# Three elementwise steps of a decoder layer moved from VectorE to GpSimd, with a new order on all engines

**Trace summary.** The page is one execution under the profiler, slowest core; times in us unless marked ns, Lnnn a source line. Parts: engine busy times, 40 slices in busy tenths (PEclk is TensorE's granted clock), DMA queues, the critical chain, the costliest instruction groups (busy, mean ns, idle before and its releaser), DMA issues.

```text
span 296.4 us, 9353 instructions
## 1 busy us (share of the span) xinstructions
PE 272.2 (92%) x3727; PEld 216.9 (73%) x3744; DVE 251.6 (85%) x696; ACT 214.4 (72%) x469; POOL 164.7 (56%) x279
## 2 busy tenths in 40 slices
PE   6899986999999999999999998999999999998835
PEld 6787675787777777787786877786878768666524
DVE  2489996897999989596988998988898898999991
ACT  2376694869588986967787788787687777785543
POOL 7248779789665746555365473817465385611200
PEclk9999998999999999999999999999999999999998
DMA  6970100000100100020101010001010000000001
GB/s 223 404 314 22 39 20 0 20 20 2 38 21 2 54 20 22 17 56 18 39 2 35 4 38 2 20 20 38 2 37 2 25 15 3 18 3 20 18 20 35
DMA packets 8682, 12.66 MB, mean 43 GB/s; under 512 B 1088, under 2 KB 7232, under 8 KB 8384
## 3 DMA queue, kind: packets, MB, share of 16 engines
q1 hardware_dynamic: 7344, 10.10, 9.9%
q10 hardware_dynamic: 1296, 1.98, 1.9%
HBM read 9.97 MB, written 2.10 MB: 41 GB/s over the span
## 4 chain that ended last, share of the span: by engine, by line
PE 46%; DVE 31%; ACT 9%; issue 7%; POOL 6%; POOLq 0%; DVEq 0%
PE psum L669 12%; PE psum L675 11%; PE psum L681 7%; PE psum L715 4%; PE psum L723 3%; PE psum L697 3%; PE psum L729 3%; DVE negmax L1070 2%; DVE hmax L1232 2%; DVE wabs L1033 2%; ACT hr L588 2%; PE psum L707 2%; DVE hh L1222 2%; DVE hh L1207 1%; DVE x L1151 1%
## 5 line engine op out<-in xcount | busy, mean ns | idle before, releaser
L723 PE MATMUL psum<-wgu_q,xqT 128*128 128x512 bf16 x111 | 28.2, 379 | 2.5 <-issue 0.5
L588 ACT ACTIVATE hr<-hh,codedc,hsc 128x1024 f32<-128x1024 f32 x16 | 19.9, 1245 | 8.2 <-DVE hsc L1257 8.2
L350 POOL TENSOR_SCALAR probB<-expB,hi_all 128x1024 f32<-128x1024 f32 x16 | 18.9, 1181 | 10.6 <-ACT expB L562 10.5
L355 POOL TENSOR_SCALAR vepsD<-mvD 128x1 f32<-128x1 f32 x16 | 6.5, 406 | 29.3 <-DVE mvD L1138 29.1
L1070 DVE TENSOR_REDUCE negmax<-psum 128x16 f32<-128x1024 f32 x16 | 19.4, 1212 | 3.7 <-PE psum L697 3.6
L312 POOL TENSOR_TENSOR fold<-probA 128x256 f32<-128x256 f32 x16 | 11.8, 738 | 16.4 <-ACT probA L488 16.4
L715 PEld LDWEIGHTS psum<-vB,probB 128*64 128x64 f32 x512 | 16.5, 139 | 5.9 <-issue 4.2
L715 PE MATMUL psum<-vB,probB 128*64 128x34 f32 x512 | 18.3, 227 | 2.7 <-issue 2.5
L593 ACT ACTIVATE hT<-psum 128x1024 bf16<-128x1024 int16 x16 | 16.3, 1021 | 5.7 <-PE psum L681 5.6
L723 PEld LDWEIGHTS psum<-wgu_q,xqT 128*128 128x128 bf16 x128 | 11.4, 98 | 12.3 <-ACT xqT L573 0.9
L328 POOL TENSOR_TENSOR probN<-probA,rsumA 128x512 f32<-128x512 f32 x16 | 16.7, 1041 | 6.7 <-DVE rsumA L1092 6.5
(11 more groups left out here) (156 smaller groups left out, 869.3 us busy)
## 6 DMA issues: line engine op xcount, KB each, us to landing
xin<-in_xs SPq DMA_DIRECT2D x16, 128.0 KB, 2.1
wgu_f<-in_wgu SPq DMA_DIRECT2D x1, 2048.0 KB, 13.8
out<-fin SPq DMA_DIRECT2D x16, 128.0 KB, 1.7
ctx_sb<-in_ctxT SPq DMA_DIRECT2D x13, 128.0 KB, 2.0
wdn_f<-in_wdn SPq DMA_DIRECT2D x1, 1024.0 KB, 15.5
vectors_sb<-in_vectors ACTq DMA_DIRECT2D x1, 514.5 KB, 7.9
wk<-in_wk SPq DMA_DIRECT2D x2, 256.0 KB, 5.4
wv<-in_wv ACTq DMA_DIRECT2D x2, 256.0 KB, 5.9
```

The source lines that it names most:

```text
L350: pool.tensor_scalar(probB(n)[:], expB(n)[:], hi_all[:, n:n + 1], E_LO, ALU.min, ALU.max)\
L588: act.activation(hr(n)[:], hh(n)[:], ACT.Identity, bias=codedc[:], scale=hsc(n)[:, 2:3])\
L723: last = pe.matmul(bank(k), x[:, c, :], wgu_q[:, c, f0:f0 + HALF], start=(c == 0), stop=(c == CC - 1))
```

**Old kernel.**

| | before |
|---|---|
| median of three runs | 299.45 us (298.6 to 300.34) |
| the profiled execution's own time | 298.17 us |
| its span | 296.4 us |
| TensorE busy | 272.2 us (92%) |
| VectorE busy | 251.6 us (85%), 696 instructions |
| ScalarE busy | 214.4 us (72%) |
| GpSimd busy | 164.7 us (56%), 279 instructions |
| chain that ended last | TensorE 46%, VectorE 31%, ScalarE 9%, issue 7%, GpSimd 6% |

**Task.**

```python
x = x + attn(layernorm(x))                     # causal, 16 heads of 16, softmax
x = x + xattn(layernorm(x), ctx, mask)         # delta = LN(rs * (probs @ v @ Wo.T + bo)) * gamma + beta
x = x + ffn(layernorm(x))

def quant_act(x):
    scale = 127.0 / clip(max(abs(x), axis=-1), EPS)
    return clip(round(x * scale), -128, 127) / scale
def ffn(x):
    a, b = split(quant_act(x) @ quant_weight(w_gate_up).T)
    return quant_act(silu(a) * b) @ quant_weight(w_down).T
```

**Modification.** Four steps, each on 128 x 256 values and done once for each of the 16 tiles, move from VectorE to GpSimd with the same operands: `do_xnA` and `do_xnB` (the norms ahead of both attentions), `do_xcC` (centring of the MLP's input) and `do_xr` (its scaling and rounding). The lists of steps of all engines and the tables of PSUM banks are new; some waits are dropped or added to fit the new order, and the fill products in TensorE's list have other counts. The arithmetic and the number of useful products are the same.

```diff
@@ GpSimd
+            def do_xnA(n):
+                pool.wait_ge(sems["rstdA"], n + 1)
+                if n >= 2:
+                    pool.wait_ge(sems["xn_t_A"], n - 1)
+                pool.tensor_scalar(xnA(n)[:], xin(n)[:], mvA(n)[:, 0:1], rstdA(n)[:], ALU.subtract, ALU.mult)\
+                    .then_inc(sems["xnA_ready"], 1)
...
+            def do_xnB(n):
+                pool.wait_ge(sems["rstdB"], n + 1)
+                pool.tensor_scalar(xnB(n)[:], x1(n)[:], mvB(n)[:, 0:1], rstdB(n)[:], ALU.subtract, ALU.mult)\
+                    .then_inc(sems["xnB_ready"], 1)
...
+            def do_xcC(n):
+                pool.wait_ge(sems["mvC"], n + 1)
+                pool.tensor_scalar(xcC(n)[:], x2(n)[:], mvC(n)[:, 0:1], None, ALU.subtract)\
+                    .then_inc(sems["xcC_ready"], 1)
+
+            def do_xr(n):
+                pool.wait_ge(sems["xmul_ready"], n + 1)
+                pool.tensor_scalar(xrC(n)[:], xcC(n)[:], sx(n)[:, 1:2], CODED, ALU.mult, ALU.add)\
+                    .then_inc(sems["xr_ready"], 1)
...
@@ VectorE: the same four steps taken out
-            def do_xnA(n):
-                dve.wait_ge(sems["rstdA"], n + 1)
-                if n >= 2:
-                    dve.wait_ge(sems["xn_t_A"], n - 1)
-                dve.tensor_scalar(xnA(n)[:], xin(n)[:], mvA(n)[:, 0:1], rstdA(n)[:], ALU.subtract, ALU.mult)\
-                    .then_inc(sems["xnA_ready"], 1)
...
@@ TensorE, end of its list
-            hold_clock(10, 4)
-            do_h_t(12); do_o_t_B(15); do_down(12); pe.wait_ge(sems["h1_done"], 14); do_yB(15)
-            hold_clock(46, 7)
-            do_xq_t(14); do_h_t(13); do_up1(14); do_up0(14); do_down(13); do_xq_t(15); do_up0(15)
-            pe.wait_ge(sems["fin_ready"], 14); do_up1(15); pe.wait_ge(sems["h1_done"], 16); do_h_t(14)
+            hold_clock(14, 7)
+            do_o_t_B(15); do_down(12); do_yB(15)
+            hold_clock(70, 7)
+            do_xq_t(14); do_h_t(13); do_up0(14); do_up1(14); do_down(13); do_xq_t(15)
+            pe.wait_ge(sems["h0_done"], 15); do_up1(15); pe.wait_ge(sems["fin_ready"], 14); do_up0(15)
+            hold_clock(69, 7)
+            pe.wait_ge(sems["h1_done"], 16); do_h_t(14)
             hold_clock(15, 7)
...
```

More of the change, by code:

```diff
@@ L53 @@
[L53 to L59, removed]
@@ L66 @@
[L66 to L70, removed]
+XT_A = (0, 1, 3, 2, 2, 1, 6, 5, 0, 2, 6, 0, 5, 3, 7, 0)
+QK_1 = (2, 1, 3, 2, 1, 1, 7, 5, 7, 7, 1, 7, 2, 3, 4, 4)
+V_1 = (0, 0, 1, 2, 4, 5, 7, 2, 4, 3, 5, 4, 6, 2, 0, 6)
+SC_A = tuple(score_set(*k) for k in ((4, 1), (4, 1), (4, 1), (4, 1), (4, 1), (1, 1), (2, 1), (3, 1), (4, 1), (0, 1), (0, 1), (4, 1), (0, 1), (0, 1), (0, 1), (2, 1)))
+PT_0 = (1, 0, 3, 5, 7, 7, 3, 2, 7, 3, 6, 5, 6, 1, 5, 6)
@@ new lines @@
+PT_1 = (3, 3, 2, 1, 7, 0, 6, 2, 4, 2, 5, 4, 5, 1, 4, 1)
+PV_A = (3, 3, 2, 7, 1, 7, 6, 2, 4, 3, 5, 2, 6, 1, 6, 1)
+Y_A = (3, 3, 1, 7, 1, 7, 6, 2, 4, 3, 7, 4, 6, 1, 6, 1)
+XT_B = (0, 3, 6, 7, 0, 1, 1, 0, 7, 2, 5, 0, 0, 4, 5, 7)
+Q_2 = (0, 3, 6, 7, 0, 1, 1, 0, 7, 4, 5, 5, 0, 4, 5, 7)
+K_2 = (0, 1, 0, 3, 3, 1, 3, 4, 4, 3, 7, 7, 4, 6, 7, 4)
+V_2 = (1, 3, 5, 6, 6, 0, 7, 7, 6, 0, 6, 7, 5, 0, 2, 1)
+SC_B = tuple(score_set(*k) for k in ((4, 1), (0, 1), (1, 1), (2, 1), (3, 1), (4, 1), (4, 1), (0, 1), (0, 1), (0, 1), (0, 1), (0, 1), (0, 1), (1, 1), (3, 1), (4, 1)))
@@ new lines @@
+PV_B = (2, 0, 0, 1, 2, 0, 3, 7, 4, 5, 7, 7, 5, 6, 2, 4)
+OT_B = (2, 0, 0, 2, 2, 2, 3, 7, 3, 4, 7, 7, 5, 6, 2, 4)
+Y_B = (7, 6, 0, 3, 3, 2, 3, 1, 3, 4, 7, 7, 5, 2, 2, 4)
+XQT = (5, 2, 6, 1, 0, 4, 7, 3, 5, 2, 7, 2, 1, 0, 4, 3)
+UP_0 = ((1, 2), (7, 1), (6, 5), (1, 3), (2, 6), (4, 5), (6, 7), (6, 7), (6, 5), (7, 6), (7, 0), (6, 5), (3, 4), (3, 0), (4, 2), (6, 4))
+UP_1 = ((0, 6), (2, 4), (1, 0), (5, 7), (4, 5), (6, 0), (0, 1), (4, 5), (4, 7), (0, 1), (1, 2), (2, 0), (1, 0), (2, 5), (5, 0), (3, 2))
@@ L73, in decoder_layer @@
+H_T = (6, 0, 5, 3, 6, 1, 1, 6, 7, 0, 7, 3, 6, 6, 2, 3)
+DOWN = (6, 4, 5, 3, 6, 7, 5, 6, 7, 0, 7, 3, 6, 6, 2, 3)
+W_SUM = 2
+BV_T = 0
+BV_Y = 0
 def decoder_layer(nc, xs, ctxT, mask, wq1, wk1, wv1, wo1, wq2, wk2, wv2, wo2, vectors, wgu, wdn,
@@ L373, in _ @@
             first_zeros()
+            second_ones()
+            do_vepsA(0); do_rstdA(0); do_xnA(0)
             causal_mask()
[L375 to L379, removed]
@@ new lines, in _ @@
+            do_rstdA(3); do_rstdA(4); do_xnA(3); do_xnA(4); do_fold32_1(0); do_vepsA(5); do_rstdA(5)
+            do_fold32_0(0); do_fold16_0(0); do_fold16_1(0); do_xnA(5); do_probN0(0); do_probN1(0); do_fold32_1(1)
+            do_fold16_1(1); do_fold32_0(1); do_fold16_0(1); do_probN0(1); do_x1b(0); do_vepsB(0); do_rstdB(0)
+            do_xnB(0); do_probN1(1); do_vepsA(6); do_fold32_1(2); do_fold16_1(2); do_rstdA(6); do_xnA(6)
+            do_fold32_1(3); do_fold32_0(2); do_fold16_0(2); do_fold32_0(3); do_fold16_0(3); do_probN0(2)
@@ new lines, in _ @@
+            do_x1b(1); do_probN1(2); do_vepsB(1); do_rstdB(1); do_xnB(1); do_fold16_1(3); do_clip(0); do_vepsA(7)
+            do_rstdA(7); do_xnA(7); do_probN0(3); do_probN1(3); do_vepsB(2); do_rstdB(2); do_xnB(2)
+            do_fold32_1(4); do_fold16_1(4); do_vepsA(8); do_vepsD(0); do_rstdD(0); do_rstdA(8); do_clip(1)
+            do_x1b(2); do_xcC(0); do_vepsC(0); do_rstdC(0); do_xnA(8); do_vepsB(3); do_rstdB(3); do_clip(2)
+            do_xr(0); do_xnB(3); do_vepsA(9); do_fold32_0(4); do_fold16_0(4); do_rstdA(9); do_xnA(9); do_probN1(4)
@@ new lines, in _ @@
+            do_vepsD(5); do_rstdD(5); do_fold16_1(8); do_rstdA(13); do_x1b(7); do_probN0(8); do_probN1(8)
+            do_vepsC(5); do_rstdC(5); do_vepsD(6); do_rstdD(6); do_xcC(5); do_xnA(13); do_fold32_0(9)
+            do_fold16_0(9); do_clip(7); do_fold32_1(9); do_fold16_1(9); do_xr(5); do_vepsC(6); do_x1b(8)
+            do_vepsB(8); do_rstdB(8); do_xnB(8); do_probN1(9); do_probN0(9); do_rstdC(6); do_fold32_1(10)
+            do_fold16_1(10); do_fold32_0(10); do_fold16_0(10); do_vepsD(7); do_rstdD(7); do_xcC(6); do_vepsA(14)
@@ new lines, in _ @@
+            do_rstdA(14); do_xnA(14); do_x1b(9); do_vepsB(9); do_rstdB(9); do_xnB(9); do_probN0(10); do_probN1(10)
+            do_fold32_1(11); do_fold16_1(11); do_fold32_0(11); do_fold16_0(11); do_vepsA(15); do_xr(6)
+            do_rstdA(15); do_xnA(15); do_probN0(11); do_probN1(11); do_vepsC(7); do_xcC(7); do_rstdC(7)
+            do_clip(8); do_vepsB(10); do_rstdB(10); do_xnB(10); do_xr(7); do_vepsB(11); do_rstdB(11); do_xnB(11)
+            do_vepsD(8); do_rstdD(8); do_x1b(10); do_vepsC(8); do_rstdC(8); do_xcC(8); do_clip(9); do_xr(8)
@@ new lines, in _ @@
+            do_xcC(10); do_probN1(14); do_probN0(14); do_vepsB(13); do_rstdB(13); do_xnB(13); do_x1b(13)
+            do_fold32_1(15); do_clip(12); do_fold16_1(15); do_xr(10); do_xcC(11); do_fold32_0(15); do_fold16_0(15)
+            do_vepsC(11); do_rstdC(11); do_probN0(15); do_vepsB(14); do_rstdB(14); do_xnB(14); do_clip(13)
+            do_probN1(15); do_vepsD(12); do_rstdD(12); do_xr(11); do_x1b(14); do_xcC(12); do_vepsC(12)
+            do_rstdC(12); do_vepsD(13); do_rstdD(13); do_xr(12); do_vepsB(15); do_rstdB(15); do_xnB(15)
@@ L415, in _ @@
+            do_x1b(15); do_clip(14); do_xcC(13); do_vepsC(13); do_rstdC(13); do_xr(13); do_clip(15); do_vepsD(14)
+            do_rstdD(14); do_xcC(14); do_vepsC(14); do_rstdC(14); do_vepsD(15); do_rstdD(15); do_xr(14)
+            do_xcC(15); do_vepsC(15); do_rstdC(15); do_xr(15)
         @block.scalar
@@ L486, in do_expA1 @@
             def do_expA1(n):
+                if n >= 2:
+                    act.wait_ge(sems["probN1_ready"], n - 1)
                 act.wait_ge(sems["sub1_done"], n + 1)
@@ new lines, in _ @@
+            do_kT0(4); do_oTB(3); do_kT1(4); do_qbd11(4); do_qbd10(4); do_qbd01(4); do_qbd00(4); do_tanh0(1)
+            do_xqT(2); do_tanh1(1); do_pT1(5); do_tanh0(2); do_pT0(5); do_tanh1(2); do_oTA(5); do_v1_10(7)
+            do_v1_11(7); do_v1_01(7); do_v1_00(7); do_expB(4); do_hr(1); do_xnT_A(9); do_v2_b(5); do_v2_a(5)
+            do_hr(2); do_hT(1); do_xnT_B(5); do_oTB(4); do_expA0(7); do_kbd0(9); do_qT(9); do_expA1(7)
+            do_qbd11(5); do_qbd10(5); do_qbd01(5); do_qbd00(5); do_kbd1(9); do_hT(2); do_pT0(6); do_pT1(6)
@@ new lines, in _ @@
+            do_xqT(3); do_v2_b(6); do_v2_a(6); do_oTA(6); do_tanh0(3); do_tanh1(3); do_v1_10(8); do_v1_01(8)
+            do_pT0(7); do_v1_11(8); do_xnT_A(10); do_v1_00(8); do_kT0(5); do_kT1(5); do_pT1(7); do_kT0(6)
+            do_kT1(6); do_expB(5); do_xnT_B(6); do_hr(3); do_v1_11(9); do_v1_01(9); do_v1_10(9); do_v1_00(9)
+            do_oTA(7); do_qbd11(6); do_qbd00(6); do_qbd10(6); do_qbd01(6); do_expA0(8); do_expA1(8); do_hT(3)
+            do_oTB(5); do_expB(6); do_xqT(4); do_xnT_B(7); do_tanh1(4); do_qbd01(7); do_qbd10(7); do_qbd11(7)
@@ new lines, in _ @@
+            do_qbd10(12); do_qbd00(12); do_qbd01(12); do_v1_10(15); do_v1_01(15); do_xqT(9); do_expA1(15)
+            do_pT1(14); do_expA0(15); do_expB(12); do_tanh0(9); do_xnT_B(13); do_pT0(14); do_tanh1(9)
```

(123 more changed lines are left out.)

491 lines of the change are left out of this document (155 added, 336 removed).

**Estimate beforehand.** The prediction took TensorE to bound most of the kernel, with VectorE close behind and first in the tail. Its terms, -3.5 + 1 - 2 = -4.5 us, took 299.45 to about 295 us, range 287 to 302.

**After the run.** New time over old: 1.0252, so slower.

The change makes the kernel slower: 307.64 us, median of four runs (304.76 to 310.26), where the kernel before takes 299.02 beside it (298.12 to 300.34); the ratio is 1.0252, with a 95% interval of 1.0206 to 1.0299. Among the four executions the time goes, by and large, with TensorE's mean granted clock: 304.76 us at 0.993, 306.14 at 0.983, 309.15 at 0.971 and 310.26 at 0.972. Four steps were moved, not the three of the title.

A forecast was written before the change was run, and what follows sets the result against it.

The forecast's parts named there:

- What bounds the kernel: Whole kernel: TensorE bounds most, busy 29.93 of 30 us between 50 and 80 us; VectorE leads in the tail, 19.35 of 20.
- Relief of VectorE: Whole kernel: 64 operations leave VectorE, 31.8 us of its 251.6, paying in full only in the tail and TensorE's scattered gaps.
- The cost on GpSimd: Whole kernel: each moved operation estimated at 450 ns on GpSimd, which gains about 29 us on 164.7.
- GpSimd can carry it over the whole span: Whole kernel: GpSimd, busy 164.7 us before, has room across the run for about 29 us of added work.
- -3.5 us in the tail: Tail: centring and rounding of about the last four tiles, (537 + 376) ns each, leave crowded VectorE, saving about 3.5 us.
- +1 for hand-overs: Last tile: added hand-overs between engines and possibly slower moved steps give back about 1 us.
- -2 in the middle: Middle of the kernel: the new order recovers 2 us of TensorE's small idle time.
- The rival: Between 50 and 80 us: 8 us of added operations saturate GpSimd, TensorE waits, about 304 us; slower had chance 0.26.

**Why the prediction was wrong.**

It forecast 295 us, faster, and the kernel takes 307.64, slower by 2.5% (1.0206 to 1.0299). The main cause is that the moved operations take 63.2 us on GpSimd and not the 29 that were reckoned. With three of them rewritten in a form that takes 478 ns each (which leaves parts of the norms out of the result), and nothing else changed, the same kernel takes 293.25 us.

- What bounds the kernel: TensorE, with VectorE close behind and VectorE first in the tail. That was right for the kernel before, where TensorE had 46% of the chain that ended last. In the changed kernel GpSimd and VectorE have 31% each and TensorE 20%.
- Relief of VectorE, 31.8 us: right in the main. Its busy time fell by 25.9 us, from 251.6 to 225.7.
- The cost on GpSimd: this is the step that failed. One operation on 128 x 256 values was put at 450 ns, from a clip of 1024 columns that takes 1181 ns and an addition of two tiles that takes 736. That treats every single-input operation alike. The two norms (subtract a column, multiply by a column) take 1237 and 1239 ns, the centring (subtract alone) 943, and only the rounding (multiply, add) 482. Three of the four lie above the upper bound of the estimate, 740 ns. The Trainium skill, GPSIMD Engine Reference, section "4.1 Engine selection", says that elementwise work with one input runs roughly at line rate on GpSimd. The traces agree for multiply and add at best, and not for the others: the centring takes 943 ns on GpSimd and 353 on VectorE, and even the rounding 482 and 352, all medians.
- "GpSimd can carry it over the whole span": only as a mean. It is busy 73% of the span, but between 44.15 and 52.06 us the chain of waits runs through it alone, and TensorE waits 3.3 us at the end of it for one norm. That longest wait owes little to the norm's form, since it is still 2.6 us with the shorter forms: small operations ahead of the norm take longer there, while VectorE clamps the rounded weights. In all TensorE waits 8.0 us for the norm of the cross-attention, and VectorE 13.2 us for the centring; with the shorter forms it is 2.9 and 7.0. With that norm alone made short the kernel takes 297.95 us, 0.9954 of the kernel before (0.9909 to 0.9998).
- The gain, -3.5 us in the tail, +1 for hand-overs and -2 in the middle: as a sum it was about right for operations of the length supposed. With them at 478 ns the kernel is 5.3 us faster than the kernel before, measured beside it (298.57 us), against the 4.5 forecast. The single terms were not measured apart. The 2 us for the middle had no row behind them, and the 3.5 us in the tail were reckoned with means of 537 and 376 ns where the medians on VectorE are 353 and 352, so that the sum comes so near may be luck.
- The rival, GpSimd saturated early and TensorE waiting, about 304 us: right that GpSimd would make TensorE wait, and near in its number; a slower kernel was given a chance of 0.26. The place and the wait were others. Between 50 and 80 us GpSimd went only from 25.76 to 26.19 of 30 us, and TensorE waited 1.2 us in all for the divisions of the self-attention's softmax, against 8.0 for the norm itself. The price was reckoned with 450 ns too.

Two other causes were tried. The new order as such is not the cause, since it is the order of the 293.25 us as well; but it pays only with the four steps on GpSimd and short. With all four back on VectorE in the new order the kernel takes 305.15 us, and in the old order with the four steps moved and each held behind its old predecessor 334.66. TensorE's lower clock adds something in some executions, but is not the main cause: with the clock held at 1.00 behind two of the three gaps it took 305.44 us, 1.0202 of the kernel before (1.0165 to 1.0239), and the unaltered change took 304.76 us in the execution with the highest granted clock (0.993), still 5.7 us above the kernel before.

What stays open: what the new order costs or gains by itself; what the hold-ups beside VectorE's clamps of the weights cost in it; the shares of the self-attention norm and of the centring were not measured one by one; and a version that computes the same norms by multiply and add, which needs the product of mean and inverse root beforehand, was not tried.

**What to carry to other kernels.**

Before work is moved to another engine, look for a row of that engine with the same pair of operations on the same kinds of operand, not only of the same size; where there is none, measure that one operation first, since here it spanned 478 to 1239 ns for the same 256 columns. On GpSimd write such a step as multiply, then add, if the arithmetic allows it. Judge the receiving engine in the stretch where its result is awaited, not by its mean load: 73% busy was enough to take 31% of the chain.
